# A gated feed-forward whose two input projections go from fp32 matmuls to three float32r passes of split operands

**Profiler page.** One profiled execution on the slowest core, in us unless ns is written; L12 is line 12 of the kernel. 1 busy time (PEld: TensorE's weight loads), 2 busy tenths in 40 slices (PEclk: granted clock), 3 DMA queues, 4 the chain that ended last, 5 costly groups with the idle time before them and its releaser, 6 DMA issues. The chain is left out here.

```text
span 1665.9 us, 29522 instructions
## 1 busy us (share of the span) xinstructions
PE 1409.9 (85%) x9181; PEld 821.2 (49%) x9239; DVE 1198.4 (72%) x2827; ACT 1114.9 (67%) x2522; POOL 461.6 (28%) x610
## 2 busy tenths in 40 slices
PE   4797677999999786894799999998598978999979
PEld 4355574777777685793122222223497452222245
DVE  6477635878778755536999999995744768999466
ACT  3454566889898675554499898986564444988733
POOL 1131434433433153572220202020464001121100
PEclk8698697999999888897699999999699897999989
DMA  2002213311300143113230304002112115222000
GB/s 84 5 1 102 80 52 105 77 39 39 77 1 1 55 126 113 57 54 103 59 89 1 89 2 109 1 1 102 54 47 84 51 48 129 73 64 51 2 1 26
DMA packets 75077, 93.81 MB, mean 56 GB/s; under 512 B 11200, under 2 KB 61504, under 8 KB 74544
## 3 DMA queue, kind: packets, MB, share of 16 engines
q1 hardware_dynamic: 67088, 77.27, 16.5%
q0 software_dynamic: 6144, 12.60, 2.5%
q10 hardware_dynamic: 1696, 2.10, 0.6%
HBM read 57.22 MB, written 34.70 MB: 55 GB/s over the span
## 5 line engine op out<-in xcount | busy, mean ns | idle before, releaser
L2386 DVE TENSOR_REDUCE MAXI<-psum 128x1 f32<-128x512 f32 x768 | 473.0, 683 | 36.7 <-PE psum L2107 32.7
L2275 ACT ACTIVATE BIG<-psum 128x512 f32<-128x512 f32 x768 | 410.8, 607 | 62.9 <-PE psum L2128 56.4
L2107 PE MATMUL psum<-KM,QS 64*128 64x512 bf16 x768 | 256.7, 404 | 41.1 <-DVE MAXI L2386 25.2
L2128 PE MATMUL psum<-QM,KM 64*128 64x512 bf16 x768 | 235.5, 389 | 2.2 <-DVE REST L2376 1.9
L2138 PE MATMUL psum<-BIG,VST 128*32 128x512 f32 x1536 | 205.9, 608 | 4.9 <-ACT OT L2289 4.2
L2973 DVE TENSOR_TENSOR LOWS<-EX,HIGHS 128x1024 fp32r<-128x1024 f32 x128 | 158.2, 1240 | 60.1 <-POOL HIGHS L3029 32.0
L2107 PEld LDWEIGHTS psum<-KM,QS 64*128 64x128 bf16 x768 | 56.9, 94 | 223.1 <-DVE MAXI L2386 194.5
L2915 ACT ACTIVATE EX<-psum 128x512 f32<-128x512 f32 x256 | 154.0, 609 | 17.3 <-PE psum L2830 17.3
L3029 POOL CAST HIGHS<-EX 128x512 fp32r<-128x512 f32 x128 | 109.5, 856 | 177.4 <-ACT EX L2915 113.7
L1214 PE MATMUL psum<-m_XT,m_W 128*128 128x128 f32 x992 | 139.3, 286 | 3.0 <-DVE m_XT L1479 2.6
L1214 PEld LDWEIGHTS psum<-m_XT,m_W 128*128 128x128 f32 x992 | 127.7, 201 | 7.4 <-DVE m_XT L1479 3.2
(11 more groups left out here) (363 smaller groups left out, 2473.6 us busy)
## 6 DMA issues: line engine op xcount, KB each, us to landing
BIG<-in_w_dram SPq DMA_DIRECT2D x24, 512.0 KB
parts<-PART SPq DMA_DIRECT2D x24, 384.0 KB, 2.6
parts<-PART SPq DMA_DIRECT2D x24, 256.0 KB, 2.2
rows<-N SPq DMA_DIRECT2D x16, 256.0 KB, 2.7
N<-y SPq DMA_DIRECT2D x16, 256.0 KB, 4.1
QS<-parts SPq DMA_DIRECT2D x32, 128.0 KB, 3.8
QS<-parts SPq DMA_DIRECT2D x14, 256.0 KB, 5.8
parts<-PART SPq DMA_DIRECT2D x24, 128.0 KB, 1.8
```

What stands on the lines that cost most here:

```text
L2107: last = pe.matmul(peaks_at(PK * n + i)[:, k, :], QS[r, buf, g, qt * P:(qt + 1) * P], KM[r, buf, g, m, :], start=True, stop=True)
L2128: pe.matmul(bank_of(("score", n, i)), KM[r, buf, g, m, kt * P:(kt + 1) * P], QM[r, n % 2, MAPS[at] // slots, :], start=True, stop=True).th ...
L2275: act.activation(EX[n % 2][:, kt, MAPS[j], :], bank_of(("score", n, i)), ACT.Exp, scale=SM_SCALE).then_inc(S["exp"].sem, 1)
L2386: dve.tensor_reduce(MAXI[:, n % 2, qt, columns], peaks_at(PK * n + i), AX, ALU.max, negate=True).then_inc(S["reduced"].sem, 1)
```

**Timings so far.**

| | us |
|---|---|
| median of three runs | 1671.85 |
| the profiled execution, its own time | 1667.77 |
| its span in the trace | 1665.9 |
| TensorE busy in the span | 1409.9 (85%) |
| VectorE busy | 1198.4 (72%) |
| ScalarE busy | 1114.9 (67%) |
| GpSimd busy | 461.6 (28%) |

**Reference program.**

```python
def _L3_ffn_ref(x, gate_w, w1, w2, w3):        # x 4 x 512 x 128; w1, w3 8 x 128 x 64; w2 8 x 64 x 128
    xf = x.reshape(B * S, D)
    logits = xf @ gate_w
    scores = softmax(logits, axis=-1)
    top_scores, top_idx = top_k(scores, 2)
    scale = zeros((T, E)).at[arange(T)[:, None], top_idx].set(top_scores)
    xs = scale.T[:, :, None] * xf[None, :, :]
    h = silu(einsum('etd,edh->eth', xs, w1)) * einsum('etd,edh->eth', xs, w3)
    y = einsum('eth,ehd->etd', h, w2)
    return y.sum(axis=0).reshape(B, S, D)

...
x = x + 0.5 * _L3_ffn_ref(_layernorm(x), gate_w, w1, w2, w3)
x = x + _L3_attn_ref(_layernorm(x), ...)
x = x + 0.5 * _L3_ffn_ref(_layernorm(x), gate_w, w1, w2, w3)
```

**Change tried.** GpSimd gets a split of each operand of the projections: a float32r copy, and the rest, the operand less the copy, in float32r too. It makes the split of the first batch's columns as the block begins, then copies the selector as before, then splits the weights, then the columns of batches 1 to 3. From the third step on (`u >= 2`) each projection is three float32r matmuls that add up in one PSUM bank (high by high, high by low, low by high). The first two steps keep their fp32 matmuls. Step 3 waits for the weights' and the first batch's rests, and the first step of each later batch for that batch's. In layer 10 the fill of a constant tile comes behind the splits. Everything else stays.

```diff
--- before.py
+++ after.py
@@ -1597,6 +1597,10 @@
         z = self.scratch("f3z", [P, 2, 2, L], F32, stage)
         th = self.scratch("f3t", [P, 2, L], F32, stage)
         hT = self.scratch("f3hT", [P, 2, IT, L], F32, stage)
+        XH = self.scratch("f3xh", [P, NT * P], F32R, stage)
+        XL = self.scratch("f3xl", [P, NT * P], F32R, stage)
+        WH = self.scratch("f3wh", [P, 2, E * H3], F32R, stage)
+        WL = self.scratch("f3wl", [P, 2, E * H3], F32R, stage)
         if not kept:
             FIX = self.scratch("f3fix", [P, 2, L], BF16, stage)
 
@@ -1604,6 +1608,8 @@
         S |= {n: self.semaphore_of(f"moe_{n}") for n in ("spread", "constants")}
         S |= {"proj": self.semaphore_of("moe_up"), "out": self.semaphore_of("moe_down"), "x": self.semaphore_of("gla_x")}
         S |= {n: self.semaphore_of(f"route_{n}") for n in ("step", "shifted", "powered")}
+        S |= {"high": self.semaphore_of("moe_copied"), "low": self.semaphore_of("at_vready"),
+              "low_weights": self.semaphore_of("at_placed")}
         stored = self.semaphore_of("stored")
         U = B * IT
         BANK_OF = (0, 1, 3, 2)
@@ -1624,8 +1630,25 @@
 
             @block.gpsimd
             def _(pool):
+                def split_columns(b):
+                    t = slice(b * L, (b + 1) * L)
+                    pool.tensor_copy(XH[:, t], nT[:, t]).then_inc(S["high"].sem, 1)
+                    pool.wait_ge(S["high"].sem, S["high"].at(b + 1 + (1 if b else 0)))
+                    pool.tensor_tensor(XL[:, t], nT[:, t], XH[:, t], ALU.subtract).then_inc(S["low"].sem, 1)
+
+                def split_weights():
+                    if not kept:
+                        pool.wait_ge(centre.sem, centre.at(4))
+                    pool.tensor_copy(WH[:], self.f3w[:]).then_inc(S["high"].sem, 1)
+                    pool.wait_ge(S["high"].sem, S["high"].at(2))
+                    pool.tensor_tensor(WL[:], self.f3w[:], WH[:], ALU.subtract).then_inc(S["low_weights"].sem, 1)
+
+                split_columns(0)
                 pool.wait_ge(weights.sem, 48)
                 pool.tensor_copy(SELB[:], self.f3sel[:]).then_inc(S["constants"].sem, 1)
+                split_weights()
+                for b in range(1, B):
+                    split_columns(b)
                 if not kept:
                     self.fill_fixed(pool, FIX)
 
@@ -1635,9 +1658,19 @@
                     b, it = divmod(u, IT)
                     if u >= 2:
                         pe.wait_ge(S["z"].sem, S["z"].at(u - 1))
+                    if u == 2:
+                        pe.wait_ge(S["low_weights"].sem, S["low_weights"].at(1))
+                    if u == 2 or (b and it == 0):
+                        pe.wait_ge(S["low"].sem, S["low"].at(b + 1))
+                    columns_of, inner = slice(b * L, (b + 1) * L), slice(it * P, (it + 1) * P)
                     for s in range(2):
-                        last = pe.matmul(banks[4 + 2 * (u % 2) + s], self.f3w[:, s, it * P:(it + 1) * P],
-                                         nT[:, b * L:(b + 1) * L], start=True, stop=True)
+                        out = banks[4 + 2 * (u % 2) + s]
+                        if u < 2:
+                            last = pe.matmul(out, self.f3w[:, s, inner], nT[:, columns_of], start=True, stop=True)
+                            continue
+                        pe.matmul(out, WH[:, s, inner], XH[:, columns_of], start=True, stop=False)
+                        pe.matmul(out, WH[:, s, inner], XL[:, columns_of], start=False, stop=False)
+                        last = pe.matmul(out, WL[:, s, inner], XH[:, columns_of], start=False, stop=True)
                     last.then_inc(S["proj"].sem, 1)
 
                 def columns(b):
@@ -1827,6 +1860,9 @@
         self.ahead["scored"].passed(B)
         for n in ("variance", "root"):
             self.norm[n].passed(1)
+        S["high"].passed(B + 1)
+        S["low"].passed(B)
+        S["low_weights"].passed(1)
         S["cols"].passed(B)
         S["ct"].passed(B)
         for n in ("parts", "constants", "shifted", "powered"):
```

**Estimate beforehand.** TensorE was taken as the limit from each stage's third step on. From 1671.85 us, the terms -11 + 1.5 + 1.5 - 0.5 were summed to about -9 us, giving 1662.5 us, range 1655 to 1671.

**After the run.** Slower: a run takes 0.53% more time than it did.

The changed kernel took 1679.62 us (median of 15 runs, 1676.67 to 1683.3) against 1670.62 us for the kernel before on the same chip (median of 15, 1663.81 to 1678.4). The ratio is 1.0053, with a 95% interval from 1.0039 to 1.0066: slower by 9 us, and the forecast was faster by 9. The profiled execution took 1678.15 us.

The account below looks back on a forecast made before the run.

Parts of the forecast that it names:

- Contention with VectorE: In both runs of the changed stage, GpSimd's splits beside VectorE's subtraction and routing chain were allowed 0.5 to 1 us a stage.
- The strongest way to the other side: Late GpSimd weights and rows: third and fifth steps wait 4 to 5 us in both runs, routing stretched 2 us; 1681 us.
- The splits in time for TensorE: First split and the weights', 6 to 8 us from stage start, should be ready when TensorE wants them about 12 us later.
- The gain of the float32r passes: Six float32r records replace four fp32 in each projection pair: about 0.4 us a step, 28 steps, 11 us.
- less 1.5 for the first steps: VectorE's 2.1 us a step exceeds the first few steps' new 1.7 us, taking back 0.5 to 1 us a stage.
- the allowance in it for changing between kinds of matmul: In each projection pair, 0.05 us added to the 1.38 us of six float32r passes.
- The tail of each stage unchanged: The tail of each of the two stages was expected to stay as it is.

**Why the prediction was wrong.**

**The main cause.** GpSimd's splits of the operands into high part and rest stop VectorE's routing chain. Each two-input instruction of 0.29 us on VectorE that starts beside a GpSimd copy or subtraction ends only when that one has ended; one took 2.38 us beside the weights' subtraction of 2.34 us. (Two-input means that both inputs lie in SBUF.) The stretch from the start of the stage to the first matmul on the routing went from 8.58 to 15.89 us in layer 10 and from 7.90 to 14.98 us in layer 12, 14.4 us in all, against 4.7 us won in the steps, and that is the loss. With the splits made but never used the stretch was as long (15.89 and 14.96 us) and the kernel took 1690.28 us; with the same splits begun after the routing chain it took 1667.2 us, 0.9962 of the kernel before (0.9940 to 0.9983).

- **Contention with VectorE, allowed for with 0.5 to 1 us a stage: this is the step that failed.** It was sized by the worst of one VectorE subtraction in the attention stage, 1.85 us for 1.23. Rows of the same attention stage, had they been set side by side by time, told what such an overlap is: VectorE's subtraction that began at 273.07 us beside a GpSimd copy (272.91 to 273.52) took 1.53 us and ended 1.08 us after the copy, and the GpSimd subtraction begun at 273.61 then took 2.14 us for 1.26 and ended 1.15 us after VectorE's. The worst case itself reads the same way: begun at 297.02 beside a GpSimd subtraction that ended at 297.79, it ended at 298.87, again 1.08 us later. It is not a slowdown by some share but a wait for the rest of the other engine's instruction, so its price is set by how long GpSimd's instructions are and how often VectorE asks. Here a chain of two dozen short instructions met about 11 to 12 us of GpSimd work, and the head paid 7.3 and 7.1 us, 14.4 us where 1.5 stood in the sum. Those 13 us too many make up most of the 18 between 9 faster and 9 slower; the steps' smaller gain makes up nearly all of the rest. With fills, which read nothing, in place of the copies and subtractions, the same chain took 8.65 and 8.22 us to its first matmul: for instructions with two SBUF inputs it is GpSimd's reading that blocks. The Trainium skill states this in "SBUF — State Buffer", under "Who interferes with whom": a VectorE instruction with two SBUF inputs contends with a GpSimd instruction that reads SBUF, and not with one that only writes, since the second input comes through a read interface that both engines share. The traces agree on each part: 2.38 us beside a subtraction, 0.29 us beside a fill, and 0.29 us for a one-input reduction beside a subtraction.
- **The strongest way to the other side, 1681 us: nearly the time measured, by the wrong road.** That the number came near is luck. It had the third and fifth steps waiting 4 to 5 us for late splits and the routing stretched by 2 us. No step waited for a split; the routing was stretched by 7 us in each run. GpSimd was hardly slowed: it kept its 1.26 us for a subtraction throughout the chain, its copies of 128x512 took at most 0.67 us for 0.61, and VectorE did nearly all the waiting.
- **The splits in time for TensorE, begun with the stage and wanted about 12 us after: right.** The weights' split ended 8.4 us after the stage's start in layer 10 and 6.0 us in layer 12, ahead even of the time at which the kernel before began its third step (12.1 and 11.6 us). But it was in time at VectorE's expense. With the splits begun only after the routing, the third step of layer 12 was idle for 3.33 us until the weights' rest came.
- **The gain of the float32r passes, 0.4 us for each of 28 steps, 11 us, less 1.5 for the first steps: the mechanism holds, the size was too high, and part of it was lost again.** Six passes took 1.57 us against 1.82, where the forecast took 1.43: the allowance in it for changing between kinds of matmul was 0.05 us and measured 0.19. A row of the attention stage told part of it, where the first float32r matmul behind a bf16 one stood 0.34 us ahead of the next (400.89 to 401.23 us) and the others 0.23. A steady step took 2.80 against 3.13, a gain of 0.33 us, of which 0.08 came from the down projection between the passes. In the kernel with fills in place of the splits, whose heads were nearly as before, the steps were 8.65 us shorter over both stages, in the quickest of its ten executions. The change as made got 4.7. (The terms of the sum, -11 + 1.5 + 1.5 - 0.5, give -8.5 and not -9; nothing hangs on it.)
- **What took the other 4 us (8.65 less 4.70): most likely the clock after the longer wait, which the forecast left out.** TensorE now waits 5.5 us (layer 10) and 11.3 us (layer 12) ahead of the routing's matmuls. In the changed kernel the granted clock from 1312.36 to 1322.00 us was 0.50, the lower of its two levels (1.2 GHz of 2.4); in the kernel before the same stretch (1305.55 to 1315.00) had 1.00, and so had the kernel with fills. From the first matmul on the routing to the last expansion, the changed kernel took 41.92 us in layer 10 and that with fills 38.67, with the same matmuls: 3.25 us. In layer 12, where the steps begin at a low clock in the kernel before as well (0.66 from 1610.24 to 1620.40 us), it is 41.20 against 40.50. With the splits made but never used, and the fp32 matmuls of the kernel before, the steps took 4.1 us longer than before (3.43 and 0.66), nearly the same price without a float32r matmul. Filler matmuls in the idle time brought back 2.3 us in the steps of one trace, though the median, 1678.95 us, is within the noise of 1679.62. So this is a second and smaller part of the loss. Its size is less sure than the main one's: at the start of layer 10 the clock also differs between executions without such a wait (TensorE's first two pairs took 3.70 us in some and 5.41 in the kernel with the splits behind the routing).
- **The tail of each stage unchanged: right**, within 0.1 us in both stages.

**What to carry to other kernels.**

Before GpSimd is given work that is "free", look at what VectorE does beside it, and count the instructions there with two SBUF inputs, and the casts: each can wait out a whole GpSimd instruction that reads SBUF, so a dependent chain of short ones is the worst neighbour, however idle GpSimd looks. Place such work beside VectorE instructions that read one input from PSUM, or reductions, here by one wait that moved the splits behind the routing (from 1.0053 to 0.9962 of the kernel before). A VectorE busy time that grows with the number of its instructions unchanged is the sign of it on the page.

**What the runs showed of the hardware beyond that.**

- A VectorE product with one input in PSUM is not held up: in the kernel with the splits behind the routing, four products of `scale` took 2.72 us together while GpSimd worked, against 2.71 before. The hidden rows' instruction, with both inputs in SBUF, took 0.89 us for 0.68 there, beginning 0.33 us before a GpSimd subtraction ended; and GpSimd's next copy, begun while it ran, took 1.07 us for 0.61. So the wait goes both ways, and whoever is second waits.
- VectorE's casts wait too, and also for a fill: in layer 10 of the changed kernel one of 0.23 us took 0.82 and ended 0.07 us after the second of two fills, and in the kernel with fills in place of the splits one took 0.65 and ended 0.09 us after the second of two. Two others there lay beside a fill and took 0.24 and 0.23 us, but that fill was about to end, and they ended 0.08 and 0.13 us after it. The section "Who interferes with whom" of "SBUF — State Buffer" in the Trainium skill names casts among the instructions that can contend with GpSimd by taking both ports; these four casts agree. The changed kernel's rows:

```profile
1310.65 0.53 POOL L330 MEMSET f3fix<- 128x512 bf16 x1
1310.89 0.82 DVE L1812 CAST f3parts<-f3left 128x128 bf16<-128x128 f32 x1
1311.12 0.52 POOL L331 MEMSET f3fix<- 128x512 bf16 x1
```

- 6 filler matmuls put into TensorE's wait for the routing in layer 10, at the full clock and with 2.1 us idle behind them, did not keep the clock up: the stretch of 11.91 us after them was granted 0.71.
